# One-hots of destination places and ranks made by ScalarE from squares, in a two-layer graph network

## What was changed

VectorE's three large operations on 35 x 49 columns are cut into five pieces of 7 x 49 each. The rank of an edge is no longer read with a product and a sum: a further matmul subtracts 8192 from the column of the edge's own bin, and VectorE takes the minimum. The one-hots of destination places (`S`) and of ranks (`RK`) are no longer made by VectorE with `is_equal`: ScalarE computes the square of (column - value) for each of 35 edge tiles and then relu(1 - 4 x square) over all of them, in place. In the order of ScalarE both sets stand behind the copy of the counts and ahead of the copy of the places.

```diff
 EL = ET * P + WIN + P
 NGR = -(-WT // QT)
 RC = (9, 9, 9, 8)
+PIECES = [(a, 7) for a in range(0, WT, 7)]
+FAR = 8192.0
 GCH = ((0, 2), (2, 4), (4, 6), (6, 9))
 MW = F + 2
 assert sum(RC) == WT and NT % 2 == 1
...
         bins = sb("bin_of", [P, WT], BF16)
         OH = sb("bin_onehots", [P, WT, NT], BF16)
         OHv = sb("bin_places", [P, WT, 2, NT], BF16)
-        junk = [sb(f"ranks_chosen{n}", [P, RC[0], NT]) for n in range(2)]
+        low = sb("lowest", [P, WT])
+        taken = sb("ranks_taken", [P, WT])
+        minus = sb("minus_rank", [P, WT])
+        nearer = sb("minus_far", [P, P], BF16)
         rank = sb("rank", [P, WT])
         RK = sb("rank_onehots", [P, WT, P], BF16)
         cnt = sb("earlier_tiles", [WT, NT], BF16)
...
         s_g = [[sem(f"rows_in{n}_{c}") for c in range(len(GCH))] for n in range(2)]
         s_pl_out = sem("places_out")
...
         block = ctx.enter_context(nc.Block())
         NC = len(RC)
         at_chunk = [sum(RC[:c]) for c in range(NC)]
...
                 act.activation(msg[g % 3][:, 0:m, 0, 0:F], pre[(s + g) % 2][:, 0:m * F].rearrange("p (t f) -> p t f", f=F), ACT.Relu)
                 act.copy(msg[g % 3][:, 0:m, 0, F + 1], same[:, g * QT:g * QT + m]).then_inc(s_rl, 1)
 
+            def squares(to, minus_of):
+                for k in range(WT):
+                    last = act.activation(to[:, k, :], t["row"][:, :], ACT.Square, bias=minus_of[:, k:k + 1])
+                last.then_inc(s_sq, 1)
+
+            def near(to):
+                return act.activation(to[:, :, :], to[:, :, :], ACT.Relu, bias=t["ones"][:, 0:1], scale=-4.0)
+
             def window(n, s):
                 counts(n)
+                act.wait_ge(s_dst, n + 1)
+                if not (isinstance(n, int) and n == 0):
+                    act.wait_ge(s_acc, n * NGR)
+                squares(S, dl)
+                act.wait_ge(s_sq, n * 2 + 1)
+                near(S).then_inc(s_s, 1)
+                act.wait_ge(s_rank, n + 1)
+                squares(RK, minus)
+                act.wait_ge(s_sq, n * 2 + 2)
+                near(RK).then_inc(s_rdy, 1)
                 placed(n)
                 for g in range(NGR):
                     relu(n, s, g)
...
                     if not (first and c < 2):
                         pe.wait_ge(s_sel, n * NC + (c - 1))
                     pe.matmul(prk[c % 2][:, 0:m * NT], upperb[:, :], OH[:, a:a + m, :], start=True, stop=False, skip_group_check=True)
+                    pe.matmul(prk[c % 2][:, 0:m * NT], nearer[:, :], OH[:, a:a + m, :], start=False, stop=False, skip_group_check=True)
                     for k in range(m):
                         last = pe.matmul(prk[c % 2][:, k * NT:k * NT + NT], t["idb"][0:WT, a + k:a + k + 1].to_broadcast([WT, P]), cnt[:, :],
                                          start=False, stop=(k == m - 1), skip_group_check=True)
...
 
         @block.vector
         def _(v):
-            LINKS = 4 + NC
+            LINKS = 5
 
             def linked(ins, n, k):
 
...
             def onehots(n):
                 if not (isinstance(n, int) and n == 0):
                     v.wait_ge(s_pl, n)
-                v.tensor_tensor(OH[:, :, :], wide(bins[:, :], WT, NT), tall(t["rowb"][:, 0:NT], WT, NT), ALU.is_equal).then_inc(s_oh, 1)
+                for a, m in PIECES:
+                    last = v.tensor_tensor(OH[:, a:a + m, :], wide(bins[:, a:a + m], m, NT), tall(t["rowb"][:, 0:NT], m, NT), ALU.is_equal)
+                last.then_inc(s_oh, 1)
                 if not (isinstance(n, int) and n == 0):
                     v.wait_ge(s_acc, n * NGR)
-                for k in range(WT):
-                    last = v.tensor_scalar(S[:, k, :], t["rowb"][:, :], dl[:, k:k + 1], None, ALU.is_equal)
-                last.then_inc(s_s, 1)
+                v.tensor_scalar(dl[:, :], dl[:, :], -1.0, None, ALU.mult).then_inc(s_dst, 1)
                 v.wait_ge(s_oh, n + 1)
-                v.tensor_tensor(OHv[:, :, 0, :], OH[:, :, :], wide(slo[:, :], WT, NT), ALU.mult)
-                v.tensor_tensor(OHv[:, :, 1, :], OH[:, :, :], wide(dlo[:, :], WT, NT), ALU.mult)
+                for c, places in enumerate((slo, dlo)):
+                    for a, m in PIECES:
+                        v.tensor_tensor(OHv[:, a:a + m, c, :], OH[:, a:a + m, :], wide(places[:, a:a + m], m, NT), ALU.mult)
 
             def choose(n):
                 for c in range(NC):
                     a, m = at_chunk[c], RC[c]
                     v.wait_ge(s_rk, n * NC + c + 1)
-                    linked(v.tensor_tensor(junk[c % 2][:, 0:m, :], prk[c % 2][:, 0:m * NT].rearrange("p (t f) -> p t f", f=NT), OH[:, a:a + m, :], ALU.mult), n, 3 + c)
-                    v.tensor_reduce(rank[:, a:a + m], junk[c % 2][:, 0:m, :], AX.X, ALU.add).then_inc(s_sel, 1)
+                    v.tensor_reduce(low[:, a:a + m], prk[c % 2][:, 0:m * NT].rearrange("p (t f) -> p t f", f=NT), AX.X, ALU.min).then_inc(s_sel, 1)
                 v.wait_ge(s_sel, n * NC + NC)
-                v.tensor_tensor(t["most"][:, :], t["most"][:, :], rank[:, :], ALU.max).then_inc(s_v, 1)
-                for k in range(WT):
-                    last = v.tensor_scalar(RK[:, k, :], t["rowb"][:, :], rank[:, k:k + 1], None, ALU.is_equal)
-                last.then_inc(s_rdy, 1)
+                v.tensor_scalar(minus[:, :], low[:, :], -1.0, -FAR, ALU.mult, ALU.add).then_inc(s_rank, 1)
+                linked(v.tensor_scalar(rank[:, :], low[:, :], FAR, None, ALU.add), n, 3)
+                linked(v.scalar_tensor_tensor(taken[:, :], low[:, :], 0.0, rank[:, :], ALU.is_lt, ALU.mult), n, 4)
+                v.tensor_tensor(t["most"][:, :], t["most"][:, :], taken[:, :], ALU.max)
 
             def split(n, g):
                 m = tiles(g)
...
             v.memset(later[:, 0:WT], 0.0)
             v.memset(later[:, WT:2 * WT], 1.0)
             v.tensor_scalar(upperb[:, :], t["row"][:, :], t["part"][:, 0:1], None, ALU.is_gt)
+            v.tensor_scalar(nearer[:, :], t["idf"][:, :], -FAR, None, ALU.mult)
             for m in msg:
                 last = v.memset(m[:, :, :, :], 0.0)
             last.then_inc(s_v, 1)
```

More of the change, by code:

```diff
@@ L308, in layer0 @@
         names = ("v", "constants", "ids_done", "onehots", "counted", "counts_kept", "ranks_up", "ranks_chosen", "placing_ready", "placed",
-                 "place_rows", "scatter_ready", "sums_ready", "relu_ready", "rest_ready", "messages_ready", "group_added", "row_kept")
-        (s_v, s_c, s_dec, s_oh, s_cnt, s_cp, s_rk, s_sel, s_rdy, s_pl, s_row, s_s, s_pre, s_rl, s_r1, s_msg, s_acc, s_out) = (sem(n) for n in names)
+                 "place_rows", "scatter_ready", "sums_ready", "relu_ready", "rest_ready", "messages_ready", "group_added", "row_kept",
+                 "dst_known", "rank_known", "squared")
+        (s_v, s_c, s_dec, s_oh, s_cnt, s_cp, s_rk, s_sel, s_rdy, s_pl, s_row, s_s, s_pre, s_rl, s_r1, s_msg, s_acc, s_out, s_dst, s_rank, s_sq) = (sem(n) for n in names)
         block = ctx.enter_context(nc.Block())
```

## The computation

```python
h = jnp.maximum(_layernorm(x, axis=-1), 0.0)
# first layer, h as node_feat
z = jnp.concatenate([node_feat[src], edge_feat], axis=-1)
m = jax.nn.relu(z @ W1 + b1) @ W2 + b2
msum = jax.ops.segment_sum(m, dst, num_segments=n_nodes)
deg = jax.ops.segment_sum(jnp.ones((dst.shape[0],), m.dtype), dst, num_segments=n_nodes)
h_new = msum / jnp.maximum(deg, 1.0)[:, None]
...
# second layer, on h of the new x
att = jnp.clip(jnp.einsum('ehd,ehd->eh', q, k), -10.0, 10.0)
expAtt = jnp.exp(att)
attNorm = jax.ops.segment_sum(expAtt, rows, num_segments=n_nodes)[rows]
res = ((expAtt / (attNorm + 1e-08))[:, :, None] * v).reshape(-1, EMB)
out = jax.ops.segment_sum(res, rows, num_segments=n_nodes)
```

## Baseline

| | |
|---|---|
| time, median of three | 4044.79 us (4044.5 to 4049.94) |
| the profiled execution's own time | 4051.06 us |
| its span | 4049.3 us |
| granted clock of TensorE, mean | 0.766 |
| busy VectorE (DVE) | 2758.8 us, 68% |
| busy GpSimd (POOL) | 2602.4 us, 64% |
| busy TensorE (PE) | 2392.2 us, 59% |
| busy ScalarE (ACT) | 818.5 us, 20% |
| busy ScalarE from 100 to 2470 us (first layer) | 226.4 of 2370 us |

### Its profile

How to read it: one execution, slowest core, us unless ns; L and a number is a source line. 1 busy time by engine, 2 the same in 40 slices (tenths; PEclk the granted TensorE clock), 3 DMA queues, 4 the chain that set the end, 5 groups by cost and what they waited for, 6 DMA issues and landing times. The chain is left out here.

```text
span 4049.3 us, 80643 instructions
## 1 busy us (share of the span) xinstructions
PE 2392.2 (59%) x28490; PEld 2026.3 (50%) x28490; DVE 2758.8 (68%) x7391; ACT 818.5 (20%) x2133; POOL 2602.4 (64%) x2415
## 2 busy tenths in 40 slices
PE   4455555444544544554545445567777877777875
PEld 3343333333333333433333334357777777777775
DVE  5666666666666666666666664867777877778776
ACT  1001100000000000010100001333333433334432
POOL 2777777777777777777777772035555555555554
PEclk9666766777666666676766665589899999989998
DMA  4333333333333333333333330053333333333333
GB/s 88 71 71 70 70 70 70 70 74 76 78 74 70 70 70 70 70 70 70 70 70 70 78 62 10 0 178 117 116 116 121 121 115 117 118 115 127 115 116 90
DMA packets 156519, 345.81 MB, mean 85 GB/s; under 512 B 70604, under 2 KB 78572, under 8 KB 149996
## 3 DMA queue, kind: packets, MB, share of 16 engines
q1 hardware_dynamic: 94888, 283.87, 26.1%
q0 software_dynamic: 55008, 56.63, 7.0%
q10 hardware_dynamic: 6372, 1.41, 0.2%
HBM read 329.85 MB, written 11.91 MB: 84 GB/s over the span
## 5 line engine op out<-in xcount | busy, mean ns | idle before, releaser
L345 POOL DMA_INDIRECT gathered<-a_table,ids x1715 | 1870.7, 1091 | 592.3 <-issue 522.4
L982 POOL TENSOR_TENSOR messages<-messages 128x476 f32<-128x476 f32 x343 | 336.5, 981 | 732.9 <-DVE messages L1027 732.9
L521 DVE TENSOR_TENSOR messages<-messages 128x256 f32<-128x256 f32 (+1 forms) x441 | 184.6, 419 | 794.7 <-ACT messages L384 794.5
L906 PE MATMUL kv_up<-qkv_parts,gathers 128*128 128x128 bf16 x7203 | 484.1, 225 | 0.0
L906 PEld LDWEIGHTS kv_up<-qkv_parts,gathers 128*128 128x128 bf16 x7203 | 432.0, 101 | 0.0
L985 POOL TENSOR_TENSOR messages<-messages 128x476 f32<-128x476 f32 x343 | 390.8, 1139 | 62.9 <-POOL messages L982 62.9
L438 PE MATMUL before_relu<-gathered,identity_f 128*128 128x256 f32 (+1 forms) x882 | 304.9, 432 | 190.6 <-DMA gathered<-a_table,ids 190.6
L943 ACT COPY scatter<-scatter_turned 128x896 bf16<-128x896 bf16 x343 | 310.9, 906 | 505.6 <-PE scatter_turned L893 505.6
L424 PE MATMUL places<-rank_onehots,bin_places 128*98 128x128 bf16 x1715 | 186.6, 305 | 372.2 <-DVE rank_onehots L514 372.2
L1002 DVE TENSOR_SCALAR gathers<-id_rows_spread,iota_part_from 128x1792 bf16<-128x1792 bf16 x343 | 383.7, 1119 | 23.2 <-DMA id_rows_spread<-id_rows 23.2
L1027 DVE TENSOR_TENSOR messages<-kv_up,messages 128x448 f32<-128x448 f32 x343 | 214.3, 625 | 230.3 <-ACT messages L955 230.3
(11 more groups left out here) (171 smaller groups left out, 3590.5 us busy)
## 6 DMA issues: line engine op xcount, KB each, us to landing
id_rows_spread<-id_rows SPq DMA_DIRECT2D x343, 448.0 KB, 3.6
edges_turned<-edge SPq DMA_DIRECT2D x196, 560.0 KB, 9.9
gathered<-a_table,ids POOLq DMA_INDIRECT x1715, 2.4
qkv_table<-qkv_parts SPq DMA_DIRECT2D x1, 7200.0 KB, 25.7
a_table<-a_rows SPq DMA_DIRECT2D x13, 128.0 KB, 1.9
id_rows<-places_kept ACTq DMA_DIRECT2D x98, 12.2 KB
out<-x_nodes SPq DMA_DIRECT2D x1, 1536.0 KB
ids<-src SPq DMA_DIRECT2D x49, 17.5 KB
```

Of the source, the lines that this page charges most:

```text
L345: pool.indirect_dma_start(G[s][:, k * F:k * F + F], None, atable, bass.IndirectOffsetOnAxis(ids[s][:, 0, k:k + 1], 0)).then_inc(s_g[s][c], 16)
L906: last = pe.matmul(pkv[slot % 2][:, m * 2 * F:(m + 1) * 2 * F], GT[slot % 2][:, m, 1, :], t["qkv"][:, J * UB + m, part, F:3 * F], start=(p ...
L982: pool.tensor_tensor(m[:, :, 1, :], m[:, :, 0, :], top[:, :, 0, :], ALU.subtract).then_inc(s_r1, 1)
```

## Forecast, written ahead of the run

The chain of placing and adding was taken to bound the first layer: 45 + 5.5 = 50.5 us, 1.8 more than the period, times 49 windows 90 us, second layer unchanged, giving 4130 us; range 3980 to 4290.

## Timing with the edit

New time over old: 1.0735, so slower.

| | before | after |
|---|---|---|
| time, median | 4044.64 us (4042.5 to 4049.94) | 4342.27 us (4340.6 to 4346.34) |
| ratio, 95% interval | | 1.0735 [1.0721, 1.0748] |
| span of the profiled execution | 4049.3 us | 4344.5 us |
| mean granted clock of TensorE | 0.766 | 0.744 |
| busy ScalarE | 818.5 us | 2213.8 us |

The account below looks back on a forecast made before the run.

Parts of the forecast that it names:

- what sets the end: First-layer window: GpSimd's period falls to about 45 us without the stall; the chain, lengthened to 50.5 us, sets the end.
- the chain of placing and adding: TensorE's groups behind the wait for gathered rows, first layer: about 45 us a window, 50.5 us after the change.
- the price of a square: ScalarE's 128-column square: 0.28 us long, one every 0.17 to 0.28, taken as 0.22; 35 take 7.7 us.
- the rest of the chain: First-layer chain of placing and adding without the added delay: about 45 us, to which 5.5 us were added.
- the prediction's own bounds for a square: ScalarE: one square every 0.17 to 0.28 us; at 0.17, full overlap, chain about 47 us and 3965 us in all.
- 1039 less 1033.12: First-layer window: ScalarE's two sets end at about 1039; placing started at 1033.12 before; claimed 5.5 us later.
- its period of 48.66 us: First layer, one 4480-edge window before the change, between TensorE's waits for gathered rows; GpSimd's 35 gathers set it.
- the second layer doesn't change: Second layer of the kernel: no change in time, so only the first layer's 49 windows add to the forecast.
- the pieces let GpSimd in between: VectorE's cut operations, first layer: remove a gather's stall of about 3 us over 0.94, GpSimd's period about 45 us.

## Afterwards

### Why the prediction had the direction right and the size wrong

The measured 4342.27 us against 4044.64 before is a loss of 298 us; the prediction said 4130 us, a loss of about 90, with 4290 as the upper end.

**The main cause.** After the change each window of 4480 edges has to wait for 28.7 us of ScalarE's work, two sets of one-hots of 35 squares (10.32 us) and one long pass (4.03 us) each, before its edges can be placed. The placing starts 28.8 us behind ScalarE's copy of the counts where it had been 18.6, and the window's period grew from 49.04 to 54.53 us, 264 us over 48 windows. Of the 10.2 us, 8.3 come from the rank set, which the placing waits for: from the start of that set to the placing it is 14.4 us on ScalarE, where it was 6.2 us on VectorE. The other 2.0 are its later start, behind the destination set. With the rank set alone put back on VectorE the kernel took 3869.20 us, 4.4% less than the kernel before, although the destination set was still made of squares; with the destination set alone put back it took 4228.24 us, still 52.14 us a window. So it isn't the number of squares that costs. It is the rank set on ScalarE, in the way of the placing and of the ReLUs behind it, and to a smaller part the destination set ahead of it on the same in-order engine.

**Right: what sets the end.** The prediction said that GpSimd's gathers, 49 us a window, would get shorter, that the chain of placing and adding would then set the period, and that ScalarE's sets lengthen it. The trace shows each of these: the mean time of a gather fell from 1091 to 958 ns, GpSimd now waits 11 us a window for a buffer, and TensorE's placing waits for ScalarE's rank set.

**Wrong: the price of a square.** This is the step that failed. The prediction took one square every 0.22 us, from copies of 896 and 448 columns, which give 0.17 us fixed and 0.82 ns a column, so at most 0.28 us for 128 columns. A square takes 386 ns and one starts every 292 ns. Those copies have no per-partition operand; the squares read one from SBUF. With that operand left out of the rank set's squares they took 292 ns instead of 386, the 35 of them 7.06 us instead of 10.32, and the kernel 4180.45 us. So the operand costs 94 ns an instruction, 6.5 us in a window's 70 squares. Without it one square started every 0.20 us, and the prediction's 0.22 would have been enough. The rest of the gap to the copies' line is the fixed part, 0.19 us here (292 ns less 128 columns at 0.82) against 0.17. The Trainium skill, "ScalarE: Activation LUTs", section "What ACT_TABLE_LOAD costs", gives 186 ns fixed and 0.833 ns a column, about 93 ns more for each pointer operand, and an overlap of about 93 ns between neighbours. The 292 and 386 ns measured here agree with it.

The two sets so took 28.7 us instead of 24, and the placing came 10.2 us later than before, where the prediction had 5.5. That is nearly all of the error in the window: 4.7 us more, less 0.7 because the rest of the chain was 44.3 us (54.53 less 10.24) and not 45. The range was narrower than the prediction's own bounds for a square: its sum gives 3965 us at 0.17 us each and about 4340 at 0.28, and the range went from 3980 to 4290. Two smaller slips nearly cancel: 1039 less 1033.12 is 5.9 us and not 5.5, and its period of 48.66 us is that of one window, where the mean is 49.04.

**Wrong: "the second layer doesn't change".** It takes 24 us more. TensorE stands 153 us in pauses with no releaser there, against 127 before. Five variants of the changed kernel were run, and all have 154 to 157 us of these pauses whatever makes the one-hots. So it comes with what they share with the change: TensorE's program with four more matmuls in each window of the first layer, and VectorE's pieces and minimum. Which of these it is, and why, was not tried and stays open.

**Half right: the pieces let GpSimd in between.** In the kernel as changed they do: gathers beside the ten multiplies take 1.11 us at most, where one had taken 4.19. But with both sets back on VectorE and the ten pieces kept, one gather in each window took 4.2 to 5.2 us again, the period was 48.34 us and the kernel 4047.78 us, no gain. There the pieces helped only beside the one-hots of the bins, where the longest gather of a window took 1.3 us at most instead of 1.8 to 2.7, 33 us over all windows. With the same work, and VectorE's 35 is_equal put behind the multiplies instead of ahead of them, the long gather was gone, the period 44.96 us and the time 3881.93 us. So in this change the gathers beside the multiplies became faster because ScalarE took the is_equal set from its place ahead of them; pieces alone did not do it. Whether undivided multiplies with no is_equal set ahead of them would also let GpSimd in was not tried; the undivided one-hots of the bins, of the same width and with no such set ahead, did hold a gather up. What GpSimd gained, 133 ns a gather, paid nothing here, because the longer chain hid it.

### What to carry to other kernels

Price a small instruction from rows with the same operands, not only the same engine: a per-partition operand put a third on the time of these 128-column activations, and leaving it out of half of them took 162 us off the kernel. Work moved to an idle engine is free only where nothing waits for it longer than before: the destination set alone on ScalarE left GpSimd as the bound (3869 us), while the rank set, which the placing waits for, cost time even alone (4228 us), and more behind the destination set (4342 us). When two engines hinder each other, the order of the instructions on the one can be worth more than their size: with both sets on VectorE the pieces gave the windows 33 us, and the order another 166 us.

### What the hardware did that was not expected

VectorE's 35 is_equal of 128 bfloat16 columns did not slow the gathers that ran beside them (0.94 to 1.01 us), and ten multiplies of 343 columns with both inputs in SBUF stretched them to 1.11 us at most. But the multiplies directly behind the is_equal set kept a gather out until the last of the ten had ended: 4.2 to 5.2 us, once a window, in the two kernels with that order. In the four kernels with the pieces and without that order no gather took more than 1.3 us. What holds GpSimd out is not shown by the profile. The Trainium skill, "SBUF — State Buffer", section "Who interferes with whom", says that the two engines share a pair of ports, which VectorE in a two-port mode holds for a whole instruction, and infers that a `tensor_tensor` does not keep GpSimd from generating descriptors. Here a gather took 2.31 us beside one `tensor_tensor` of 1715 columns and 4.25 us across ten of 343, which doesn't fit that inference; and what stood ahead of the ten decided whether they kept the gather out.
